# Loads and stores of 125 rows: one transfer each in place of one of 112 rows and one of 13

**Trace summary.** The page is one execution under the profiler, slowest core; times in us unless marked ns, Lnnn a source line. Parts: engine busy times, 40 slices in busy tenths (PEclk is TensorE's granted clock), DMA queues, the critical chain, the costliest instruction groups (busy, mean ns, idle before and its releaser), DMA issues. The chain is left out here.

```text
span 4332.3 us, 50721 instructions
## 1 busy us (share of the span) xinstructions
PE 2669.3 (62%) x9455; PEld 1689.9 (39%) x9455; DVE 2922.4 (67%) x6750; ACT 998.1 (23%) x2688; POOL 3239.9 (75%) x2545
## 2 busy tenths in 40 slices
PE   5743878787786767666588888432168810455554
PEld 3322444444454545444355555332145500222222
DVE  8983777777777999997699999322269910444443
ACT  0001222222222333332244444100011100222221
POOL 5777888888885777775588888577647778788887
PEclk9985888888876555555555555555555555555555
DMA  8211222222223555554444444111135522111111
GB/s 219 53 30 42 64 63 64 61 61 63 64 61 98 136 134 134 132 134 104 92 113 114 115 113 111 30 16 14 12 88 144 145 36 18 40 41 41 39 41 33
DMA packets 538171, 337.08 MB, mean 78 GB/s; under 512 B 356381, under 2 KB 479434, under 8 KB 537877
## 3 DMA queue, kind: packets, MB, share of 16 engines
q1 hardware_dynamic: 289045, 231.00, 19.2%
q0 software_dynamic: 141504, 63.14, 10.7%
q10 hardware_dynamic: 107582, 42.55, 4.3%
HBM read 188.88 MB, written 152.61 MB: 79 GB/s over the span
## 5 line engine op out<-in xcount | busy, mean ns | idle before, releaser
L731 POOL DMA_INDIRECT out_rows<-l_o,l_ixe x400 | 496.4, 1241 | 150.4 <-issue 131.7
L835 PE MATMUL banks<-place,sort_hiT 125*125 125x400 f32 x800 | 414.3, 653 | 30.7 <-DVE sort_hiT L787 29.3
L2333 PE MATMUL banks<-ident,l_h 125*64 125x125 f32 x400 | 92.3, 412 | 464.4 <-DVE l_h L232 464.3
L710 PEld LDWEIGHTS banks<-w_sb,n_z 128*125 128x125 f32 x1600 | 322.4, 310 | 140.8 <-issue 130.9
L724 POOL DMA_INDIRECT c_g<-qs_dst_by_edge,c_ixj x200 | 274.3, 1371 | 115.9 <-issue 108.6
L718 POOL DMA_INDIRECT t_g<-h_by_edge,t_ix x200 | 251.7, 1259 | 124.0 <-ACT t_ix L1496 73.7
L710 PE MATMUL banks<-w_sb,n_z 128*125 128x64 f32 x1600 | 340.4, 401 | 0.0
L372 POOL DMA_INDIRECT xq<-in_x,src_i x200 | 251.5, 1258 | 102.1 <-issue 102.1
L1125 POOL DMA_INDIRECT sorted_edges<-rec,c_ixp x200 | 261.5, 1307 | 68.6 <-issue 59.7
L718 POOL DMA_INDIRECT c_words<-node_words,c_ixd x200 | 253.9, 1269 | 61.0 <-issue 61.0
L718 POOL DMA_INDIRECT c_words<-node_words,c_ixs x200 | 253.4, 1267 | 61.0 <-issue 57.0
(11 more groups left out here) (397 smaller groups left out, 7014.7 us busy)
## 6 DMA issues: line engine op xcount, KB each, us to landing
n_x<-in_x SPq DMA_DIRECT2D x100, 224.0 KB
n_xb<-in_x SPq DMA_DIRECT2D x100, 224.0 KB
out_rows<-n_o SPq DMA_DIRECT2D x100, 224.0 KB
terms<-zeros ACTq DMA_DIRECT2D x3, 5943.4 KB
sort_src<-src_by_tile SPq DMA_DIRECT2D x50, 244.1 KB
sort_hi<-hi_by_edge SPq DMA_DIRECT2D x50, 244.1 KB
out_rows<-l_o,l_ixe POOLq DMA_INDIRECT x400, 2.9
terms<-t_tr SPq DMA_DIRECT2D x50, 127.0 KB
```

What stands on the lines that cost most here:

```text
L710: ins = pe.matmul(bank[7][0:P, (h * U + u) * C:(h * U + u + 1) * C], self.Z[h][:, tile_at(u)], w4_sb[:, :], start=False, stop=h * U + u == ...
L731: pool.indirect_dma_start(out=table, out_offset=bass.IndirectOffsetOnAxis(ap=ix[:, u:u + 1], axis=0), in_=rows_sb[:, u * f:(u + 1) * f], i ...
L835: ins = pe.matmul(self.sel[0:P, a, 0:HALF], self.hiT[b][:, i * P:(i + 1) * P], place[:, a * HALF:(a + 1) * HALF], start=True, stop=True)
L2333: ins = pe.transpose(lane(bank[4 * a + i][0:C, 0:CE], u), rU(H[a])[:, i * U + u, :], ident[0:P, 0:P])
```

**Timings so far.**

- time before, median of 3: 4330.54 us (4326.84 to 4334.06)
- profiled execution, its own time: 4334.06 us
- profiled execution, span: 4332.3 us
- mean granted clock of TensorE: 0.612 of full speed
- PE busy over the span: 2669.3 us (62%)
- DVE busy: 2922.4 us (67%)
- ACT busy: 998.1 us (23%)
- POOL busy: 3239.9 us (75%)
- moved by DMA: 337.08 MB, mean 78 GB/s
- q1, the SP queue: 289045 packets, 231.00 MB, 19.2% of 16 engines
- q10, the ACT queue: 107582 packets, 42.55 MB, 4.3% of 16 engines
- q0, the GpSimd queue: 141504 packets, 63.14 MB, 10.7% of 16 engines

**Task.**

```python
def _L2_gnn_ref(x, edge_index, edge_attr, u, batch, W1, b1, W2, b2):
    row = edge_index[0]
    seg_sum = jax.ops.segment_sum(edge_attr, row, num_segments=N)      # edge_attr: 25000 x 32
    seg_max = jax.ops.segment_max(edge_attr, row, num_segments=N)
    cnt = jax.ops.segment_sum(jnp.ones((edge_attr.shape[0], 1), edge_attr.dtype), row, num_segments=N)
    seg_mean = seg_sum / jnp.maximum(cnt, 1.0)
    seg_max = jnp.where(cnt > 0, seg_max, 0.0)
    h = jnp.concatenate([seg_sum, seg_max, seg_mean, u[batch]], axis=1)
    h = jax.nn.relu(h @ W1 + b1)
    return h @ W2 + b2
...
h = jnp.maximum(_layernorm(x, axis=-1), 0.0)
x = x + _L0_gnn_ref(h, ...)
h = jnp.maximum(_layernorm(x, axis=-1), 0.0)
x = x + _L1_gnn_ref(h, ...)
h = jnp.maximum(_layernorm(x, axis=-1), 0.0)
x = x + _L2_gnn_ref(h, edge_index, edge_attr_32, L2_gnn_u, batch0, ...)
h = jnp.maximum(_layernorm(x, axis=-1), 0.0)
x = x + _L3_gnn_ref(h, edge_index, edge_weight1, ...)
```

**Change tried.** In the third layer's stage each of the three loads and two stores of a chunk on the SP queue, and the load of the attributes on the ACT queue, becomes one transfer of 125 rows instead of two. The bytes, their order and the buffers stay. A transfer adds 16 to its semaphore, so the counts waited for are halved.

```diff
--- before.py
+++ after.py
@@ -1995,23 +1995,21 @@
                         if exists(CHUNKS, m, k - 2):
                             c, b, q = 2 * m + k - 2, k % 2, m + (k - 2) // 2
                             sp.wait_ge(delta_r[b], q + 1)
-                            for part in PARTS:
-                                sp.dma_start(chunk_rows(delta_src, c)[part, :, :], r3(H[b])[part, :, :]).then_inc(kept_h[b], 16)
+                            sp.dma_start(chunk_rows(delta_src, c), r3(H[b])).then_inc(kept_h[b], 16)
                             sp.wait_ge(o_r[b], q + 1)
-                            for part in PARTS:
-                                sp.dma_start(chunk_rows(x3[E:2 * E, :], c)[part, :, :], r3(O[b])[part, :, :]).then_inc(kept_o[b], 16)
+                            sp.dma_start(chunk_rows(x3[E:2 * E, :], c), r3(O[b])).then_inc(kept_o[b], 16)
                         if exists(CHUNKS, m, k):
                             c, b, q = 2 * m + k, k % 2, m + k // 2
                             if exists(CHUNKS, m, k - 2):
                                 sp.wait_ge(o_r[b], q)
-                            for buf, table in ((D, series), (B0, base_src), (D2, terms[3])):
-                                for part in PARTS:
-                                    sp.dma_start(r3(buf[b])[part, :, :], chunk_rows(table, c)[part, :, :]).then_inc(d_in[b], 16)
+                            sp.dma_start(r3(D[b]), chunk_rows(series, c)).then_inc(d_in[b], 16)
+                            sp.dma_start(r3(B0[b]), chunk_rows(base_src, c)).then_inc(d_in[b], 16)
+                            sp.dma_start(r3(D2[b]), chunk_rows(terms[3], c)).then_inc(d_in[b], 16)

                     pipeline(sp, turn, CHUNKS, 0, 2)
                     for b in range(2):
-                        sp.wait_ge(kept_h[b], 32 * PAIRS)
-                        sp.wait_ge(kept_o[b], 32 * PAIRS)
+                        sp.wait_ge(kept_h[b], 16 * PAIRS)
+                        sp.wait_ge(kept_o[b], 16 * PAIRS)

                 @block.vector
                 def _(dve):
@@ -2047,9 +2045,9 @@
                             b, q = (k - 1) % 2, m + (k - 1) // 2
                             ch = Chain(dve, rl, (2 * m + k - 1) * KR)

-                            dve.wait_ge(d_in[b], q * 96 + 96)
+                            dve.wait_ge(d_in[b], q * 48 + 48)
                             if exists(CHUNKS, m, k - 3):
-                                dve.wait_ge(kept_h[b], q * 32)
+                                dve.wait_ge(kept_h[b], q * 16)
                             ch.link(dve.tensor_tensor(out=r3(H[b]), in0=r3(D[b]), in1=r3(D2[b])[:, :, 0:C], op=ALU.add))
                             ch.link(dve.tensor_tensor(out=r3(H[b]), in0=r3(H[b]), in1=rows(swap[:, :], U), op=ALU.add))
                             dve.wait_ge(l2_mm[b], q + 1)
@@ -2057,7 +2055,7 @@
                             dve.wait_ge(delta_r[b], q + 1)
                             if exists(CHUNKS, m, k - 3):
                                 dve.wait_ge(sent[b], q * (16 * U))
-                                dve.wait_ge(kept_o[b], q * 32)
+                                dve.wait_ge(kept_o[b], q * 16)
                             dve.tensor_tensor(out=O[b][:, :], in0=H[b][:, :], in1=B0[b][:, :], op=ALU.add).then_inc(o_r[b], 1)
                             assert ch.n == KR

@@ -2070,8 +2068,7 @@
                             c, b, q = 2 * m + k, k % 2, m + k // 2
                             if exists(CHUNKS, m, k - 2):
                                 act.wait_ge(a_T[b], q)
-                            for part in PARTS:
-                                act.dma_start(r3(AR[b])[part, :, 0:2 * ATTR], chunk_rows(pay, c)[part, :, HEAD:HEAD + 2 * ATTR]).then_inc(a_in[b], 16)
+                            act.dma_start(r3(AR[b])[:, :, 0:2 * ATTR], chunk_rows(pay, c)[:, :, HEAD:HEAD + 2 * ATTR]).then_inc(a_in[b], 16)
                             act.activation(r3(AR[b])[:, :, 2 * ATTR:], brd(rcnt[:, bass.ds(c * U, U)], U, ATTR), ACT.Copy).then_inc(rc_r[b], 1)

                     def turn(m, k):
@@ -2094,7 +2091,7 @@
                     def transposed(m, k):
                         if exists(CHUNKS, m, k):
                             b, q = k % 2, m + k // 2
-                            pe.wait_ge(a_in[b], q * 32 + 32)
+                            pe.wait_ge(a_in[b], q * 16 + 16)
                             pe.wait_ge(rc_r[b], q + 1)
                             if exists(CHUNKS, m, k - 2):
                                 pe.wait_ge(mean_r[b], q)
```

**Effect.** Run time went up by 1.4%.

| | before | after |
|---|---|---|
| median | 4329.55 us (4326.84 to 4334.06) | 4386.88 us (4382.37 to 4393.27) |
| ratio | | 1.0136, 95% interval 1.0124 to 1.0148 |
| span of the profiled execution | 4332.3 us | 4378.0 us |
| one chunk of the third layer's stage | 5.88 us | 7.10 us |

A forecast was written before the change was run, and what follows sets the result against it. The prediction took five DMA engines, in place of DVE, to bound the third layer's 50 chunks: 50 x (9.2 - 5.88) = +166 us, or about 4495 us, range 4435 to 4565 us.

The forecast's parts named there:

- That every transfer of 125 rows gets the same five engines: Third layer's stage: all whole transfers share 5 of 16 DMA engines, read from two next-stage loads with share 0.3.
- That the issues that go gain nothing: Third layer's stage: five SP-queue issues and one ACT-queue issue a chunk go; neither paces the chunks, so almost nothing gained.
- 9.2 us a chunk on five engines: Third layer's stage: transfers on five engines need 8.7 to 10.1 us a chunk, likeliest 9.2, and set the pace.
- The SP queue's five transfers: Five loads and stores a chunk on five engines: 5.8 us at 45 ns a packet, 7.3 us by today's 36 engine-us.
- The attributes: Attribute loads of a chunk hold engines for 11.3 us, so 2.3 us on five engines.
- The scatters: Scatters of a chunk hold engines for 9.1 us; taken to stay spread over 16 engines, 0.6 us.
- The pace it was compared with: Third layer's stage before the change: DVE (VectorE) sets the pace, one chunk every 5.88 us, busy 45.98 of 50 us.
- The other side of the forecast: Successive transfers start on different engines, all 16 share the load, DVE keeps the pace: about 4322 us; chance of faster 0.04.

**Why the prediction had the direction and not the size.**

The forecast was 4495 us (4435 to 4565); the time was 4386.88 us, 57.3 us over the time before and not 166. The direction and the mechanism held; the time of a chunk on the five engines was mis-sized.

**The cause.** A transfer of 125 rows runs on 5 of the 16 DMA engines, and all of the stage's loads and stores get the same five. These become full and set a pace of 7.10 us a chunk (a chunk is 500 edges, and the stage has 50), where VectorE had set 5.88. Four measurements show it. With two transfers again, but cut as 115 and 10 rows, the kernel still took 4376.1 us against 4325.9, a ratio of 1.0114, and its chunk was 0.96 of 7.10 us, as 24 rows on the fullest engine are of 25. With the attribute load alone cut again, and the other five transfers whole, it took 4350.4 us. With that load alone made whole it took 4327.2 us, no change. With all six whole and the loads issued ahead of the stores it kept the whole loss (4384.3 us, ratio 1.0136), so it is not a chain of waits that the order of the issues makes longer.

**That every transfer of 125 rows gets the same five engines: right.** It was read from two loads of this form in the next stage: a DMA share of 0.3 while they run, and 260 packets, 125 rows and 5 closing packets for each. The stage after the change shows the same, 5.34 of 16 engines' worth of packet time on its two queues, and cutting the load on the ACT queue took VectorE's wait for the SP queue's loads from 40.9 to 18.3 us in 200. The Trainium skill, page "DMA: Bandwidth & Descriptors", section "Why a DMA increments its semaphore by 16 and not by 1", says that the engines' number is "the largest k ≤ 16 that divides" the sizes of the slowest dimension, and that the SP and ACT queues use the lowest-numbered ones. The 5 closing packets for 125 rows and the 115 rows that cost what 125 do agree with it; which numbers the engines have, no view here shows.

**That the issues that go gain nothing: not contradicted.** With the attribute load whole and the rest cut, one issue a chunk fewer, the time was that of before (ratio 0.9994 to 1.0013), and VectorE kept its 5.88 us a chunk. No run leaves out the five issues of the SP queue alone, as that takes the whole transfers with it.

**The step that failed: 9.2 us a chunk on five engines; it was 7.10.** This term of the forecast's sum was built from recorded packet times and was 2.1 us too large. The miss has four parts.

- The SP queue's five transfers were put at 5.8 to 7.3 us, and the sum, 8.7 to 10.1 us, was entered at 9.2, 0.5 us above its low end. The high end came from the 36 engine-us a chunk of the stage before the change, which holds some 100 packets a chunk more, closing packets of engines that the whole transfers do not use, and 48.8 ns a packet. After the change the packets took 45.5 ns and 5.8 us a chunk: the low end, which had been read from loads of the very form that the change makes.
- The attributes were put at 11.3 engine-us, 2.3 us on five engines, from 50 us of the trace; over 200 us of it they are 10.3. After the change they took 17.9 ns a packet and 1.8 us: 0.5 us less.
- The scatters were put at 0.6 us. Leaving them out saved 0.43 us a chunk: 0.17 us less.
- The largest part: packet times were added up as if an engine handled one packet at a time. With the scatters left out, 7.53 us of recorded packet time for each of the five engines fit into 6.67 us: 0.86 us less. The kernel before had a sign of it. These are the windows view and the DMA view of a microsecond in which its next stage runs two whole loads almost alone:

```profile
3692.00:3693.00 1.00, 0.00 (x0) 0.00 (x0) 0.00 (x0) 0.00 (x0) 0.69 (x2) 0.50 0.34 118
...
q1 hardware_dynamic: 120, 0.12, 33.4%
q0 software_dynamic: 2, 0.00, 0.7%
```

The last two numbers of the first line are the DMA share and the rate, 118 GB/s. The two loads' own 33.4% is 5.3 engines' worth of packet time for transfers on five engines: 107%, as after the change.

Together that is 0.5 + 0.5 + 0.17 + 0.86 = 2.0 of the 2.1 us; the rest is rounding. How the overlap divides between the SP queue and the attributes stays open. A second attribute load, into a spare tile, cost 1.40 us for its recorded 1.8, but TensorE was made to wait for it and the late queue had become the other one. Cutting the attribute load again gave back 0.75 us a chunk (7.10 to 6.35). If the 112 rows spread over 16 engines and the 13 over 13, the cut leaves 7 + 1 rows of the 25 on the fullest engine and takes 0.68 of the load off it; by that estimate the whole load costs 0.75 / 0.68 = 1.1 us.

**The pace it was compared with was nearly right.** The forecast took VectorE's 5.88 us for the pace of before. GpSimd's scatters ended the stage and already took 5.99 us a chunk (200 of them from 3195.5 to 3493.4 us), so the slower pace cost 55 us at their end. The first landings, 5 us later, made up the rest.

**What would have come closer.** The rate, not the packet times. The two whole loads of the next stage moved 118 GB/s in the microsecond shown above, two packets of the gathers included. The five loads and stores and the attributes of a chunk are 5 x 128 + 128 = 768 kB; at 118 GB/s that is 6.5 us, and with the 0.6 us for the scatters 7.1, all of it from the kernel before. Without the scatters the measured rate was a flat 114 GB/s, or 6.7 us a chunk, and the scatters cost 0.43.

**The other side of the forecast**, that later transfers start on other engines and all 16 share the load, at about 4322 us, did not come: the kernel took 4386.88 us, and the DMA share fell from 0.60 to 0.41 although the SP queue never ran empty. Even with all 16 engines sharing the load, the 8 us of that forecast are not likely, as GpSimd's scatters, at 5.99 us a chunk before, stood behind VectorE; no run tried it.

**What to carry to other kernels.**

Count the rows of a transfer before joining or cutting it: here 125 rows (or 115) ran on 5 engines and 112 on more, and cutting 125 as 112 and 13 was worth 57 us, while the cut as 115 and 10 was worth hardly anything (1.0114 in place of 1.0136). A few full DMA engines cost nothing as long as they need less time for a chunk than the compute engine that sets the pace: one such load among six was free, five of six cost 24 us (4350.4 against 4325.9), all six 57. Forecast the pace of a few full engines from the rate in GB/s that transfers of the same form reach while alone, not from a sum of packet times, which overlap and change with the load.

**What the runs showed of the hardware.**

- Recorded packet times add up to more than five engines have: the two queues' to 107% after the change, and with the scatters' 8.0%, if these spread evenly, to 115%; with the scatters left out, to 113%.
- Five engines moved 114 GB/s without a gap, mostly in packets of 1 KB and 256 bytes, 23 GB/s an engine.
- An average DMA share of 0.41 was a full DMA path: the average over 16 engines hid five full ones. Before, with 0.60, neither VectorE nor TensorE waited for these transfers.
- The Trainium skill, page "DMA: Bandwidth & Descriptors", section "Rules for kernel authors", says of two transfers to disjoint partition halves "Don't bother", since both halves use all 16 engines. Here the single transfer of 125 rows has five engines, and the measurement decides: with the cut at row 112 the kernel is faster, 4329.55 against 4386.88 us.
